# Suffix sums scanned from the normalised input and then projected, in an attention layer on one core

## The edit

The suffix scan now reads `turned(p)`, the transposed normalised input in SBUF, in place of the transposed v; its result is then projected with the v weights (`times(wbd[:, 2, :], suf_t)`) in place of being transposed. The transposes of v are gone, and so is the addition of v's bias: ScalarE copies v without bias from the bank to `v_all`. Since the weights of each query sum to one, the bias is carried through the last projection: at setup a product of the widened bias with `wr_sb` is added to `br_sb`, and `by_sb` is added at the end instead. For pieces 0 and 1 the stages are placed anew, and in the loop the scan stands at unit 33 of the first step of a pair and the suffix fill at unit 12 of the second, before at 18.

```diff
-           "rescale": 35, "fill v": NAU + 4, "read v": NAU + 5, "fill vt": NAU + 12, "read vt": NAU + 14,
-           "fill suf": NAU + 18, "read suf": NAU + 19, "fill ffn": NAU + 20, "read ffn": NAU + 21,
-           "gate": NAU + 24, "keep v": NAU + 5, "tanh": NAU + 23}
+           "rescale": 35, "scan": 33, "fill v": NAU + 4, "read v": NAU + 5,
+           "fill suf": NAU + 12, "read suf": NAU + 14, "fill ffn": NAU + 20, "read ffn": NAU + 21,
+           "gate": NAU + 24, "tanh": NAU + 23}
...
-BETWEEN = {("fill v", 0): -1, ("read v", 0): -1, ("scale", 0): -1, ("near", 0): -1, ("fill vt", 0): -1,
-           ("read vt", 0): 0, ("keep v", 0): -1, ("far", 0): 4, ("rescale", 0): 5, ("fill suf", 0): 1,
+BETWEEN = {("fill v", 0): -1, ("read v", 0): -1, ("scan", 0): -1, ("scale", 0): -1, ("near", 0): -1,
+           ("far", 0): 4, ("rescale", 0): 5, ("fill suf", 0): 1,
...
-           ("fill v", 1): 7, ("read v", 1): 8, ("keep v", 1): 9, ("scale", 1): 8, ("near", 1): 27,
-           ("fill vt", 1): 11, ("read vt", 1): 12, ("far", 1): 28, ("rescale", 1): 31, ("fill suf", 1): 15,
-           ("read suf", 1): 17, ("fill ffn", 1): 32, ("read ffn", 1): 33, ("tanh", 1): 34, ("gate", 1): 36}
+           ("fill v", 1): 7, ("read v", 1): 8, ("scan", 1): 9, ("scale", 1): 8, ("near", 1): 27,
+           ("far", 1): 28, ("rescale", 1): 31, ("fill suf", 1): 12,
+           ("read suf", 1): 13, ("fill ffn", 1): 32, ("read ffn", 1): 33, ("tanh", 1): 34, ("gate", 1): 36}
...
# ScalarE
-                elif stage == "keep v":
-                    act.wait_ge(S["v_done"], p + 1)
+                elif stage == "read v":
+                    act.wait_ge(S["v_full"], p + 1)
                     act.activation(v_all[:, bass.ds(piece_block(p), PB), :, 0:HE],
-                                   v_p[:, :, :].rearrange("p n (h e) -> p n h e", e=HE), ACT.Copy)\
+                                   mix_ps[:, :].rearrange("p (n h e) -> p n h e", n=PB, e=HE), ACT.Copy)\
                         .then_inc(S["v_copied"], 1)
...
# TensorE
-                    return S["v_done"], n + 1
-                if kind == "vt":
-                    pe.wait_ge(S["v_done"], n + 1)
-                    quarters(lambda to, i: pe.transpose(to, v_p[:, i, :], ident[:, :]), "vt_full")
-                    return S["scanned"], n + 1
+                    return S["v_copied"], n + 1
                 if kind == "suf":
                     pe.wait_ge(S["scanned"], n + 1)
-                    quarters(lambda to, i: pe.transpose(to, suf_t[:, P * i:P * (i + 1)], ident[:, :]), "suf_full")
+                    quarters(times(wbd[:, 2, :], suf_t), "suf_full")
...
                     pe.transpose(mix_ps[:, 0:P], wf_dq[:, :], ident[:, :]).then_inc(S["wf_full"], 1)
-                    read[0] = S["wf_ready"], 1
+                    pe.wait_ge(S["weights_used"], 3)
+                    pe.matmul(mix_ps[:, P:2 * P], bv_wide[:, :], wr_sb[:, :], start=True, stop=True)\
+                        .then_inc(S["by_full"], 1)
+                    read[0] = S["wf_ready"], 2
...
# VectorE
+                dve.tensor_tensor(by_sb[:, :], mix_ps[:, P:2 * P], br_sb[:, :], ALU.add)\
+                    .then_inc(S["wf_ready"], 1)
...
-                elif stage == "read v":
-                    dve.wait_ge(S["v_full"], p + 1)
-                    if later(p):
-                        dve.wait_ge(S["v_copied"], p)
-                    dve.tensor_tensor(v_p[:, :, :], mix_ps[:, :].rearrange("p (n d) -> p n d", n=PB),
-                                      bv[:, :].rearrange("p (a d) -> p a d", a=1).to_broadcast([P, PB, D]), ALU.add)\
-                        .then_inc(S["v_done"], 1)
-                elif stage == "read vt":
-
-                    dve.wait_ge(S["vt_full"], p + 1)
+                elif stage == "scan":
+
+                    dve.wait_ge(S["xt_copied"], p + 1)
...
-                    dve.tensor_tensor_scan(suf_t[:, ::-1], mix_ps[:, ::-1], turned(p)[:, :],
+                    dve.tensor_tensor_scan(suf_t[:, ::-1], turned(p)[:, ::-1], turned(p)[:, :],
```

More of the change, by code:

```diff
@@ L323, in program @@
         bqk = sb("bqk", [P, 2])
-        bv = sb("bv", [P, P])
+        bv = sb("bv", [P, 1])
+        bv_wide = sb("bv_wide", [P, P])
+        by_sb = sb("by_sb", [P, D])
         wr_sb = sb("wr_sb", [P, D])
@@ L350, in program @@
         qk_p = sb("qk_p", [P, 2, NP3, PT], BF16)
-        v_p = sb("v_p", [P, PB, D])
         suf_t = sb("suf_t", [P, PT])
@@ L397, in program @@
                 split_stored
-                v_full v_done v_copied vt_full scanned carry_done suf_full suf_done
+                by_full v_full v_copied scanned carry_done suf_full suf_done
                 xs_done half_done fine_done pos_done neg_done far_done xq_done xdq_done
@@ L680, in do @@
                 elif what == "SETUP" and of[0] == "weights":
-                    act.wait_ge(S["weights_used"], 2)
+                    act.wait_ge(S["weights_used"], 3)
+                    act.wait_ge(S["by_full"], 1)
                     act.wait_ge(S["wf_full"], 1)
@@ L690, in _ @@
             for dst, src in (
-                (bv[:, :], bqkv[2 * HE:].rearrange("(a b e) -> a b e", a=1, b=1).to_broadcast([P, H, HE])),
+                (bv[:, :], bqkv[2 * HE:].rearrange("(a e f) -> a e f", a=1, f=1).to_broadcast([H, HE, 1])),
                 (wf_raw[:, :], wffn),
@@ L905, in weights @@
                 dve.reciprocal(risc[:, :], isc[:, :]).then_inc(S["weights_used"], 1)
+                dve.tensor_copy(bv_wide[:, :], bv[:, 0:1].to_broadcast([P, P])).then_inc(S["weights_used"], 1)
                 dve.wait_ge(S["pool_const"], 4)
                 dve.tensor_copy(count[:, :], count_i[:, :]).then_inc(S["weights_used"], 1)
-                dve.wait_ge(S["weights_used"], 2)
+                dve.wait_ge(S["weights_used"], 3)
                 for b in range(B):
@@ L913, in weights @@
                         .then_inc(S["setup_dve"], 1)
+                dve.wait_ge(S["by_full"], 1)
+                dve.wait_ge(S["wf_ready"], 1)
+                dve.tensor_tensor(by_sb[:, :], mix_ps[:, P:2 * P], br_sb[:, :], ALU.add)\
+                    .then_inc(S["wf_ready"], 1)
             def prepare(stage, p):
@@ L1003, in finish @@
                     dve.tensor_tensor(y1[:, :, :], mix_ps[:, :].rearrange("p (n d) -> p n d", n=PB),
-                                      br_sb[:, :].rearrange("p (a d) -> p a d", a=1).to_broadcast([P, PB, D]),
+                                      by_sb[:, :].rearrange("p (a d) -> p a d", a=1).to_broadcast([P, PB, D]),
                                       ALU.add).then_inc(S["y1_done"], 1)
```

## The computation

```python
def reference(x, Wqkv, bqkv, Wr, br, weight_fp8, bias, input_scale, weight_scale):
    # x: (4, 1024, 128) float32; H = 16 heads of HE = 8
    xn = _layernorm(x, axis=-1)
    # attention
    xh = xn.reshape(b, c, h, he).transpose(0, 2, 1, 3)
    qkv = jnp.einsum('bhce,ef->bhcf', xh, Wqkv) + bqkv      # Wqkv: (8, 24)
    q, k, v = jnp.split(qkv, 3, axis=-1)
    att = jnp.einsum('bhqe,bhke->bhqk', q, k) / jnp.sqrt(jnp.float32(he))
    mask = jnp.tril(jnp.ones((c, c), dtype=att.dtype), k=-1)
    att = jax.nn.softmax(att * mask, axis=-1)
    out = jnp.einsum('bhqk,bhke->bhqe', att, v)
    s = out.transpose(0, 2, 1, 3).reshape(b, c, d) @ Wr + br
    # gate
    x_q = jnp.clip(xn / input_scale, -448, 448)
    x_dq = x_q.astype(float8_e4m3fn).astype(float32) * input_scale
    g = _silu(jnp.einsum('bsi,oi->bso', x_dq, weight_fp8 * weight_scale) + bias)
    return x + s * g
```

## The kernel as it stood

| | |
|---|---|
| time, median of 3 | 608.0 us (606.2 to 610.43) |
| span of the profiled execution | 609.6 us |
| PE (TensorE matmul) | 526.4 us, 86% |
| PEld (weight load) | 245.9 us, 40% |
| DVE (VectorE) | 478.9 us, 79% |
| ACT (ScalarE) | 455.6 us, 75% |
| POOL (GpSimd) | 332.4 us, 55% |
| mean granted TensorE clock | 0.955 |

### One profiled run, no edit

One profiled execution on the slowest core, in us unless ns is written; L12 is line 12 of the kernel. 1 busy time (PEld: TensorE's weight loads), 2 busy tenths in 40 slices (PEclk: granted clock), 3 DMA queues, 4 the chain that ended last, 5 costly groups with the idle time before them and its releaser, 6 DMA issues.

```text
span 609.6 us, 14922 instructions
## 1 busy us (share of the span) xinstructions
PE 526.4 (86%) x4003; PEld 245.9 (40%) x4065; DVE 478.9 (79%) x856; ACT 455.6 (75%) x949; POOL 332.4 (55%) x692
## 2 busy tenths in 40 slices
PE   0437689999999998988989898998989899989994
PEld 0124343544354434444344343444344434443432
DVE  6579888889889788976889678878889697879513
ACT  0324279888988898776987788877987788787882
POOL 5422449545763676473863658454853646463641
PEclk9957589999999999997999899999999999999998
DMA  5068104211330215021420306002430302030001
GB/s 140 9 182 253 44 3 155 80 41 43 136 100 20 63 65 172 4 60 36 152 82 1 95 1 207 26 17 78 147 86 1 97 2 80 3 97 2 2 5 49
DMA packets 50862, 43.24 MB, mean 71 GB/s; under 512 B 4864, under 2 KB 50816, under 8 KB 50816
## 3 DMA queue, kind: packets, MB, share of 16 engines
q1 hardware_dynamic: 47600, 42.36, 23.2%
q10 hardware_dynamic: 3216, 0.33, 0.4%
HBM read 21.31 MB, written 20.97 MB: 69 GB/s over the span
## 4 chain that ended last, share of the span: by engine, by line
PE 57%; DVE 9%; issue 9%; ACT 7%; DMA 6%; POOL 6%; ACTq 3%; SPq 2%; POOLq 0%; DVEq 0%; another core or an unknown queue 0%
PE pv_ps L822 16%; PE s_ps L789 15%; PE st_ps L803 15%; DVE tops L1019 4%; DMA q_op<-top_t 4%; ACT probs L653 3%; PE mix_ps L719 3%; PE mix_ps L768 3%; PE mix_ps L731 2%; DMA split_dram<-qk_p 1%; ACTq L697 1%; ACTq L702 1%; DVE tops L1028 1%; ACT diag L628 1%; SPq L528 1%
## 5 line engine op out<-in xcount | busy, mean ns | idle before, releaser
L653 ACT ACTIVATE probs<-st_ps 128x512 f32<-128x512 f32 (+2 forms) x624 | 321.8, 569 | 87.1 <-PE st_ps L803 54.7
L1019 DVE TENSOR_REDUCE tops<-s_ps 128x1 f32<-128x512 f32 (+4 forms) x496 | 296.0, 633 | 67.7 <-PE s_ps L789 62.6
L789 PE MATMUL s_ps<-k_op,q_op 96*128 96x128 bf16 (+3 forms) x1152 | 233.9, 282 | 28.2 <-DVE tops L1019 14.7
L803 PE MATMUL st_ps<-q_op,k_op 128*128 128x512 bf16 (+3 forms) x706 | 204.7, 326 | 1.3 <-ACT probs L653 0.6
L1188 POOL TENSOR_SCALAR_AFFINE_SELECT probs<-probs 128x128 f32<-128x128 f32 (+2 forms) x368 | 124.5, 351 | 121.3 <-ACT probs L653 118.1
L822 PE MATMUL pv_ps<-probs,v_op 128*32 128x512 f32 (+3 forms) x1536 | 164.7, 501 | 0.9 <-POOL probs L1188 0.5
L803 PEld LDWEIGHTS st_ps<-q_op,k_op 128*128 128x128 bf16 x768 | 68.3, 98 | 150.2 <-ACT probs L653 101.4
L789 PEld LDWEIGHTS s_ps<-k_op,q_op 96*128 96x128 bf16 x1152 | 100.3, 100 | 63.1 <-DVE tops L1019 24.4
L628 ACT ACTIVATE diag<-s_ps 128x512 f32<-128x512 f32 x128 | 76.7, 599 | 15.1 <-PE s_ps L789 15.1
L1146 POOL TENSOR_SCALAR_AFFINE_SELECT diag<-diag 128x1024 f32<-128x1024 f32 x64 | 70.3, 1098 | 32.2 <-ACT diag L628 30.5
L1028 DVE TENSOR_REDUCE tops<-diag 128x8 f32<-128x1024 f32 x64 | 77.5, 1211 | 5.9 <-POOL diag L1146 5.4
(11 more groups left out here) (113 smaller groups left out, 424.7 us busy)
## 6 DMA issues: line engine op xcount, KB each, us to landing
split_dram<-qk_p SPq DMA_DIRECT2D x36, 384.0 KB, 3.4
q_op<-split_dram SPq DMA_DIRECT2D x32, 288.0 KB
k_op<-split_dram SPq DMA_DIRECT2D x32, 288.0 KB
x_all<-L_attn_x SPq DMA_DIRECT2D x4, 512.0 KB, 8.4
out<-y SPq DMA_DIRECT2D x8, 256.0 KB, 2.4
split_dram<-qk_p SPq DMA_DIRECT2D x6, 288.0 KB, 4.2
split_dram<-probs SPq DMA_DIRECT2D x6, 288.0 KB, 4.0
split_dram<-qk_p SPq DMA_DIRECT2D x6, 96.0 KB, 2.2
```

Of the source, the lines that this page charges most:

```text
L653: act.activation(probs[:, n % RING, 0:w], st_ps[:, n % STBANKS, 0:w], ACT.Exp, scale=SCALE)\
L789: mm = pe.matmul(s_ps[:, n % SBANKS, c * w:(c + 1) * w], q_op[0:MROW, par, h, P * i:P * (i + 1)], k_op[0:MROW, par, h, P * k0:P * (k0 + nk ...
L803: mm = pe.matmul(st_ps[:, n % STBANKS, c * nq:(c + 1) * nq], k_op[:, par, h, P * kb:P * (kb + 1)], q_op[:, par, h, q0:q0 + nq], start=True ...
L1019: dve.tensor_reduce(tops[:, half, i % 4, heads[0]:heads[-1] + 1, slot], s_ps[:, n % SBANKS, 0:len(heads) * nk * P].rearrange("p (h k) -> p ...
```

## Timing with the edit

Change in run time: +2.2%.

The changed kernel takes 623.4 us (median of 4 runs, 617.96 to 628.58), the kernel before 607.85 us; the ratio is 1.022 (95% interval 1.015 to 1.029). It is slower by 15.5 us and lies outside the forecast range. The ratio is taken from the fast runs alone, and the run of 628.58 us is a slow one.

The account below looks back on a forecast made before the run. The prediction took TensorE to set the pace in the main stretch (busy 166.99 of 180 us). From 608.0 us it took 2 us for the loop and 2 us for the start, giving 604.0 us, range 599.0 to 608.5.

Parts of the forecast that it names:

- TensorE's work in the loop: In the loop: dropped transposes save 0.60 us a piece, the suffix projection adds 0.46; 0.8 us gained over six pieces.
- the forecast gain of 4 us: Whole kernel: 2 us off the loop and 2 us off the start, from 608.0 to 604.0 us.
- About 1 us from VectorE's shorter queue: In the loop: VectorE loses the 0.69 us bias addition, and its shorter queue gives about 1 us over six pieces.
- ScalarE's late release of the bank: Loop, counter-case: ScalarE frees the shared bank about 0.8 us later in each of six pieces, costing 5 us, near 609 us.
- The start: Before the loop: 3.1 us leave the serial chain, perhaps 0.8 and 1 us return, second piece saves 0.7; net about 2 us.

## Looking back

### Why the prediction was wrong

The forecast was 604.0 us (599.0 to 608.5), against 607.85 before; the kernel took 623.4. The main cause is the scan of the suffix sums in the loop. The change gave it two operands in SBUF, where one had been in PSUM, and put it next to GpSimd's select of the diagonal scores. Two such instructions shut each other out: at 305 us the scan takes 2.10 us instead of 1.28, VectorE falls behind, TensorE stands for 1.68 us instead of 0.86, and its clock falls to the lower level a few microseconds later. The second cause is that ScalarE frees the shared bank late after v, worth 4.0 to 7.0 us. With the scan's second, bypassed operand read from PSUM, at the same place, the kernel took 615.0 us, 8.4 us less; with VectorE copying v in both kernels, the same edit took 619.4 to 608.2, 11.2 us less.

Point by point:

- **TensorE's work in the loop: right as far as can be seen.** The prediction took 0.60 us off each piece for the transposes and added 0.46 for the projection. The projection of the sums measured 5.3 us for five pieces (1.06 each). With the scan at its old place and v copied by VectorE, the kernel has this projection and took 606.2 us, ratio 0.999 (0.995 to 1.002), so the projection costs nothing that can be told from the noise. But neither is the forecast gain of 4 us there, with both causes of the loss taken away.
- **"About 1 us from VectorE's shorter queue": the step that failed.** The prediction took this off the loop for the addition of 0.69 us that goes, and had no term for the loop's scan at all, though the diff moves it from unit 14 of the second step to unit 33 of the first and changes its source. So the scan stood in the sum as if it kept its old 1.27 us, and what runs beside it was not looked at. Four of the six scans in the loop took 2.10 us, and at the other two GpSimd's select did. In place of a gain of 1 us the shut-out cost 8.4 and 11.2 us in the two pairs of kernels that differ in the operand. The new places of the scan and of the suffix fill cost some 2 us without it (615.0 to 613.2, and 608.2 to 606.2).
- **ScalarE's late release of the bank: right as a mechanism, wrongly kept out of the sum.** It stood in the prediction as the strongest way to the other side, with 0.8 us a piece and 5 us in all, ending near 609 us and so outside the range that was given. TensorE did wait 6.0 us in six pieces for the copy of v, and with the shut-out gone each piece is 0.95 us longer for it. Giving the copy back to VectorE took off 4.0 us in the changed kernel, 7.0 us with the scan at its old place and 6.8 us with its second operand in PSUM. What decides it can be read before: VectorE stood idle for v (1.7 us over five pieces), so it read the bank at once, while ScalarE had exponentials and a diagonal copy to do first.
- **The clock: not in the forecast.** Three traces have the shut-out (the changed kernel, the same with VectorE copying v, the same with an unused load added). In their loops from 90 us on TensorE was at half clock for 27.3, 20.5 and 6.8 us; in the four traces without it at the new place (the scan back at its old place, or its operand in PSUM, each with ScalarE and with VectorE copying v) for 6.8, 3.4, 6.8 and 0 us (10.2 in the kernel before). Of the 12 long scans in the three traces 7 are followed by a fall of the clock within 5 us of their start, of the 24 scans in the four traces none; other falls are in both. The changed kernel's loop took 8.9 us longer than the same loop with the unused load added, with 20.5 us more at half clock, 0.43 us for each if all of it is the clock's. The difference of the means, 18.2 - 4.3 = 13.9 us, would then be worth 6.0 us. Between two traces with the same 6.8 us at half clock, that with the unused load and that with only the operand moved to PSUM, the shut-out itself is worth 2.6 us (loops of 516.2 and 513.6 us; 4 x 0.83 = 3.3 us of longer scans). Together that is 8.6 us beside the 8.4 measured, but it is an estimate from few traces, so how the loss divides between clock and waits stays open.
- **The start: earlier, as forecast, by an amount that stays unclear.** Net 2 us were expected. From the scaling of the gate's weights to the first row maximum the one trace of the kernel before has 29.6 us, the changed kernel 28.0, and the six edits of it 27.6 to 29.0, so by these traces the new order saves 0.6 to 2.0 us. The rest of the 7.0 us by which the changed kernel's first maximum came earlier (60.3 us, before 67.3) lies ahead of that and varies: seven traces of this start have the first maximum between 60.3 and 64.1 us. The spread load of the old bias holds ScalarE's queue for 4.91 us, but with it added the first maximum came at 63.9 us and the time was 622.9 us, so what it costs can't be told from the spread.

On the shut-out, the Trainium skill's page "SBUF — State Buffer", section "SBUF: two separate sides", says that VectorE and GpSimd have one pair of SBUF ports in common, that it is locked and not divided, and that a VectorE instruction takes it when it has two SBUF inputs and GpSimd's reads SBUF. By that rule the one that starts second begins when the first ends. The traces agree, but for 0.2 us: at 305 us the rest of the select and the whole scan would be 1.02 + 1.28 = 2.30 us, and the scan took 2.10. It is 2.10 us in both orders, where 1.28 and 1.09 are normal, and with one operand in PSUM both keep those while they overlap.

### What to carry to other kernels

When a change moves an instruction or swaps an operand from PSUM to SBUF, price it again at its new place: read which GpSimd instruction runs there, and count the operands of VectorE's that lie in SBUF, a bypassed one too. A reader of a shared bank belongs on the engine whose queue is empty when the bank is full; ask who that is, not who has the least work in total. And where the engine that sets the pace is TensorE, a stall of under 2 us elsewhere can cost more than itself: here the clock fell behind 7 of 12 such scans.

### What was unexpected of the hardware

- A scan with a bypassed second operand in SBUF still shuts GpSimd's select out, and is shut out by it: 2.10 us instead of 1.28 or 1.09. With the operand in PSUM neither is longer. At the scan's old place the exclusion is there too but cheap. With the scan put back there (the first two lines) a select that starts 0.6 us after a scan with two SBUF operands takes 1.55 us; in the kernel before (the last two), 0.8 us after a scan with one in PSUM, it takes 1.09:

```profile
120.78 1.27 DVE L950 TENSOR_TENSOR_SCAN suf_t<-xn_t,carry 128x512 f32<-128x512 f32 x1
121.39 1.55 POOL L1145 TENSOR_SCALAR_AFFINE_SELECT diag<-diag 128x1024 f32<-128x1024 f32 x1 [1.14 <-ACT diag L629]
...
123.67 1.27 DVE L951 TENSOR_TENSOR_SCAN suf_t<-mix_ps,carry,xn_t 128x512 f32<-128x512 f32 x1
124.48 1.09 POOL L1146 TENSOR_SCALAR_AFFINE_SELECT diag<-diag 128x1024 f32<-128x1024 f32 x1 [1.18 <-ACT diag L628]
```

- Two traces of one loop differ by 8.9 us: 525.1 us with 27.3 us at the lower clock, and 516.2 us with 6.8. A loop time from a single trace has to be read beside that number.
- After a load of 64 KB spread in pieces of 32 bytes, the next load's issue on the same queue took 4.91 us (4.45 in the kernel before, where a later one took 5.52). In the six traces without the spread load each issue on that queue takes 0.44 to 0.61 us.
